# Splitting all 39 fields of an interaction network's second layer, and loading chunk 0 ahead of chunk 1

## The chip, the core and the metric

The kernel runs on one core of one Trainium2 chip. The metric is the device time in microseconds of that core; lower is better. Each time is a median of several runs, and one further run was recorded by the hardware profiler.

## The reference

The computation is two layers of field interactions, on `x_emb` of shape 512 x 39 x 16 (batch, fields, embedding). Each layer multiplies every row of its input with every field, element by element, and contracts the products with a weight matrix. The outputs are summed over the embedding.

```python
x = x_emb
outs = []
for W in (W0, W1):                       # 128 x 39*39, then 128 x 128*39
    last = x.shape[1]                    # 39, then 128
    inter = (x[:, :, None, :] * x_emb[:, None, :, :]).reshape(B, last * F, D)
    x = jnp.einsum('bid,hi->bhd', inter, W)
    outs.append(x.sum(axis=-1))
return jnp.concatenate(outs, axis=-1)    # 512 x 256
```

## The kernel before

The 512 x 16 columns (batch by embedding) are cut into 16 chunks of 512.

**First layer.** For each chunk, VectorE multiplies gathered rows of x with each other (`product(c, s)`, s = 0, 1, 2, two tiles of 128 x 512 each), TensorE multiplies the six product tiles with weights (`pairs(c, s)`), and `squares(c)` adds the squares of the fields. The squares of chunks 2 to 15 come by another way: GpSimd loads `x_sq`, ScalarE squares it (`square`), VectorE takes the rest (`low_squares`), and GpSimd's transfers place the pieces in `s_tile` (`place_squares`), for which `squares(2)` and later ones wait.

**Splitting.** A float32 matmul is replaced, from chunk 3 on, by three matmuls of type fp32r: ScalarE rounds an operand to a high part (`high`), VectorE subtracts it to get a low part (`low`), and TensorE multiplies high by high, high by low and low by high.

**Between the layers.** `x1_to_sbuf` copies a chunk's result out of PSUM, `turn_x1` transposes it on TensorE, `turned_to_sbuf` copies that out, `groups` contracts it with block-diagonal x over the embedding, and four `p_to_sbuf` copy the 128 x 39 x 512 tensor `p` out, a chunk at a time. Here the sum over the embedding is already made, so the second layer is a contraction of `p` with W1 over 39 fields.

**Second layer.** It accumulates in `out_acc[h]` for each half h of the batch (256 columns). Of the 39 fields, 3 (`PLAIN`) are multiplied in float32 by `layer1(h)`, L646 to L652, and 36 (`LATE`) are split: `late_w1_to_high` and `late_w1_to_low` split the weights in three pieces of 12 fields, `late_p_to_high` and `late_p_to_low` split p in 18 parts (nine for each half) of four fields, and `layer1_late(part)` issues twelve matmuls for each. The high parts of p lie in six buffers that reuse the memory of the first layer's operands, so the first of them has to wait until `pairs(15, 1)` is done (`step_done[1]`).

Every engine runs its own list in the order in which the code is written, and semaphores join the lists. ScalarE's list at the end is chunk 15's pass through the loop at L414, then L437 to L455; VectorE's is L564 to L571; TensorE's is L687 to L699. The loads at the start are issued by SyncE (L260 to L275) on one queue.

Of the kernel before, what the change touches and what calls it, by code (L numbers as in the profile page):

```python
# [13 lines left out]
F = 39  # L14
D = 16
H = 128
COLS = B * D
CW = 512
CHUNKS = COLS // CW
GROUP = P // D  # L20
GROUPS = CW // P
# [4 lines left out]
HALF = B // 2  # L26
# [5 lines left out]
XW = ROWS * CW  # L32
# [16 lines left out]

W1_PARTS = 13  # L50
WARM = 3
LATE = 36
PLAIN = F - LATE
LATE_W1 = 3
LF = 4
LATE_HALF = LATE // LF
LATE_PARTS = 2 * LATE_HALF
PART = LF * HALF

# [21 lines left out]
def build(nc, x_rows, x_groups, x_first, x_squares, identity, w0, w1, out):  # L81
    ctx = ExitStack()
    with ctx:
# [29 lines left out]

        with nc.sbuf_tensor("late", [P, XS * XW + 2 * SPLIT * CW + 4 * CW], F32R) as late:

            w1_high = [late[:, at:at + LATE // LATE_W1 * H] for at in (XW, 2 * XW, 0)]
            p_high = [late[:, at:at + PART].rearrange("p (j b) -> p j b", j=LF)
                      for at in range(XS * XW, XS * XW + 2 * SPLIT * CW + 4 * CW, PART)]
        assert LATE // LATE_W1 * H <= XW and 2 * SPLIT * CW % PART == 0 and (CHUNKS - 1) % XS == 0
        x_in = sb("x_in", [P, XS * XW])  # L120

        with nc.sbuf_tensor("early", [P, SPLIT * CW], F32) as early:
# [84 lines left out]
            return c >= WHOLE_PAIRS and (c - WHOLE_PAIRS) % 2 == 0  # L207

        def late_w1(part):
            n = LATE // LATE_W1 * H  # L210
            return slice(PLAIN * H + part * n, PLAIN * H + (part + 1) * n)

        def late_p(part):
            h, n = divmod(part, LATE_HALF)
            first = PLAIN + n * LF
            return slice(first, first + LF), slice(h * HALF, (h + 1) * HALF)

        @block.sync
        def _(sp):
# [39 lines left out]

            load_three(0)  # L260
            load_w0(0)
            load_three(1)
            load_fourth(0)
            load_w0(1)
            load_w0(2)
            load_fourth(1)
            sp.wait_ge(squares_zero, 1)
            sp.dma_start(sq_first[0:SQ, :, :], x_first[:, :].rearrange("p (c n) -> p c n", n=CW))\
# [23 lines left out]
        def _(pool):  # L292
# [21 lines left out]
            pool.memset(sq_first[:, :, :], 0.0).then_inc(squares_zero, 1)  # L314
            pool.memset(blocks[:, :, :, :, :], 0.0).then_inc(blocks_zero, 1)

            pool.wait_ge(w0_loaded[2], 16)
            load_squares(0)
            place_squares(WHOLE)
            load_squares(1)  # L320
# [6 lines left out]
        def _(act):  # L327
# [63 lines left out]
            def late_p_to_high(part):  # L391
                if part == 0:
                    act.wait_ge(step_done[1], CHUNKS)
                if part == 4:
# [19 lines left out]
            for c in range(2, CHUNKS):  # L414
                x1_to_sbuf(c - 1)
                if split_sixth(c):
                    high_sixth(c)
                if c == 2:
                    act.wait_ge(w0_summed, 3)
                    act.activation(w0_sixth_high[:, :], w0_whole[:, 1, :], ACT.Copy).then_inc(sixth_weights_high, 1)  # L420
                if c + 1 < CHUNKS:
                    high(c + 1, 0)
                    high(c + 1, 1)
                turned_to_sbuf(c - 1)
                if c == 2:

                    act.wait_ge(weights_low, 4)
                    act.wait_ge(step_done[1], WHOLE_PAIRS)
                for g in range(GROUPS):
                    p_to_sbuf(c - 2, g)  # L430
                if c + 2 == CHUNKS:
                    late_w1_to_high(0)
                elif c + 1 == CHUNKS:
                    late_w1_to_high(1)
                if c % PER_PIECE == 2 and c // PER_PIECE + 1 < PIECES:
                    square(c // PER_PIECE + 1)
            late_p_to_high(0)  # L437
            x1_to_sbuf(CHUNKS - 1)
            late_p_to_high(1)
            for g in range(GROUPS):  # L440
                p_to_sbuf(CHUNKS - 2, g)
            turned_to_sbuf(CHUNKS - 1)
            late_p_to_high(2)
            late_p_to_high(3)
            late_w1_to_high(2)
            late_p_to_high(4)
            late_p_to_high(5)
            for g in range(GROUPS):
                p_to_sbuf(CHUNKS - 1, g)
            for part in range(6, LATE_PARTS):  # L450
                if part == LATE_HALF:
                    act.wait_ge(p_out, GROUPS * CHUNKS)
                late_p_to_high(part)
# [4 lines left out]
        def _(dve):  # L458
# [70 lines left out]
            dve.memset(s_tile[:, :, :].bitcast(F32), 0.0).then_inc(places_zero, 1)  # L529
            product(0, 0)  # L530
            sum_w0(0)
            product(1, 0)
            product(0, 1)
            sum_w0(1)
            product(0, 2)
            sum_w0(2)
            product(1, 1)
            product(1, 2)
            product(2, 0)
# [6 lines left out]
            for c in range(2, CHUNKS):  # L546
# [14 lines left out]
                    late_w1_to_low(0)  # L561
                if c % PER_PIECE == 0 and c // PER_PIECE < PIECES:
                    low_squares(c // PER_PIECE)
            late_w1_to_low(1)  # L564
            late_p_to_low(0)
            late_p_to_low(1)
            late_p_to_low(2)
            late_p_to_low(3)
            late_w1_to_low(2)
            for part in range(4, LATE_PARTS):  # L570
                late_p_to_low(part)  # L571

        @block.tensor
        def _(pe):
# [68 lines left out]
                        if g > pair:  # L643
                            mm.then_inc(p_done, 1)

            def layer1(h):  # L646
                if h == 0:
                    pe.wait_ge(w1_loaded, 16 * W1_PARTS)
                pe.wait_ge(p_out, GROUPS * CHUNKS // 2 * (h + 1))
                for j in range(PLAIN):  # L650
                    pe.matmul(out_acc[h], w1_in[:, j * H:(j + 1) * H], p[:, j, h * HALF:(h + 1) * HALF],
                              start=(j == 0), stop=False)  # L652

            def layer1_late(part):
                (fields, rows), h = late_p(part), part // LATE_HALF
                pe.wait_ge(w1_low_done, part % LATE_HALF * LF * LATE_W1 // LATE + 1)
                pe.wait_ge(p_low_done, part + 1)
                for n, j in enumerate(range(fields.start, fields.stop)):
                    w_part, w_at = divmod(j - PLAIN, LATE // LATE_W1)
                    w_high = w1_high[w_part][:, w_at * H:(w_at + 1) * H]  # L660
                    high, low = p_high[part % len(p_high)][:, n, :], p_low[:, j, rows]
                    pe.matmul(out_acc[h], w_high, high, start=False, stop=False)  # L662
# [5 lines left out]
            for n in range(WARM):  # L668
                pe.matmul(x1_acc[1][:, :], x1[:, 0:P], x1[:, :], start=True, stop=True)
            pairs(0, 0)  # L670
            pairs(1, 0)
            pairs(0, 1)
            pairs(0, 2)
            squares(0)
            pairs(1, 1)
            turn_x1(0)
# [21 lines left out]
            for part in range(LATE_HALF, LATE_PARTS):  # L698
                layer1_late(part)  # L699


# [50 lines left out]
```

## Time and profile before

| | us |
|---|---|
| median of 3 runs | 151.03 (150.72 to 151.19) |
| the profiled execution's own time | 151.3 |
| its span in the profile | 149.2 |
| TensorE busy | 143.2 (96% of the span) |
| VectorE busy | 123.9 (83%) |
| ScalarE busy | 99.7 (67%) |
| GpSimd busy | 27.5 (18%) |
| SyncE's queue q1, share of 16 DMA engines | 44.6% |

The profile's times count from the start of the span. PE is TensorE, DVE is VectorE, ACT is ScalarE, POOL is GpSimd, SP is SyncE; L651 is line 651 of the kernel. A float32 matmul shows as two records, an fp32r matmul as one. Durations of neighbouring instructions overlap by a little under 0.1 us, so the cost of one in a row of them is read from start to start. The ends of matmuls are modelled, so the same holds for TensorE.

### The profile page before, as it was taken

The page shows a single profiled execution, that of the slowest core. Times are in us where ns is not written, and L with a number is a line of the kernel's source. Part 1 is how long each engine was busy: PE and PEld are TensorE (multiplying, and loading weights), DVE is VectorE, ACT ScalarE, POOL GpSimd, SP SyncE. Part 2 cuts the span into 40 slices and gives each one's busy share as a digit, 9 for nine tenths or more (in the row PEclk, how much of TensorE's full clock was granted, in tenths as well). Part 3 has the DMA queues.
Part 4 walks back from the last instruction along what each step waited for, and adds up shares of the span by engine and source line. Part 5 has one row for each costly group of instructions (what it writes and reads, how often), then busy time and mean ns, then how long its engine had stood idle before and what let it go on. Part 6 is the DMA issues. An engine that isn't in the chain of part 4 may idle for free.

```text
span 149.2 us, 2264 instructions
## 1 busy us (share of the span) xinstructions
PE 143.2 (96%) x823; PEld 104.8 (70%) x823; DVE 123.9 (83%) x117; ACT 99.7 (67%) x169; POOL 27.5 (18%) x53
## 2 busy tenths in 40 slices
PE   6989999999999999999999999999999799999993
PEld 3234446668687767868786776778677699999992
DVE  3477879799999999998999999999863799999500
ACT  3104255777788895698849599685949999985301
POOL 8001045310441404405043040312000000000000
PEclk9999999999999999999999999999999999999999
DMA  4999989796968769684958868224000001000101
GB/s 153 348 357 320 357 344 287 242 311 178 293 208 315 209 277 289 205 329 119 354 156 308 275 192 321 103 62 134 0 0 2 0 4 70 0 4 0 35 0 35
DMA packets 9994, 26.85 MB, mean 180 GB/s; under 512 B 2732, under 2 KB 5804, under 8 KB 8192
## 3 DMA queue, kind: packets, MB, share of 16 engines
q1 hardware_dynamic: 7568, 22.31, 44.6%
q0 software_dynamic: 2416, 4.41, 9.4%
q8 instruction: 6, 0.10, 0.3%
q14 instruction: 4, 0.03, 0.1%
HBM read 23.09 MB, written 0.52 MB: 158 GB/s over the span
## 4 chain that ended last, share of the span: by engine, by line
PE 88%; DMA 4%; DVE 3%; ACT 2%; issue 1%; SPq 1%; ACTq 0%
PE x_acc L588 21%; PE p_acc L641 13%; PE x_acc L603 8%; PE x_acc L602 8%; PE x_acc L601 8%; PE turned L627 4%; DMA x_in<-x_rows 4%; PE x_acc L617 3%; PE out_acc L662 3%; PE x_acc L664 3%; PE x_acc L663 3%; PE x_acc L662 3%; PE out_acc L663 3%; PE out_acc L664 3%; DVE w_low L518 1%; ACT p L366 1%
## 5 line engine op out<-in xcount | busy, mean ns | idle before, releaser
L475 DVE TENSOR_TENSOR z<-x_in 128x1024 f32<-128x1024 f32 x31 | 37.7, 1223 | 6.6 <-DMA x_in<-x_rows 3.3
L343 ACT ACTIVATE z_high<-z 128x1024 fp32r<-128x1024 f32 x26 | 27.5, 1057 | 19.7 <-DVE z L475 19.5
L480 DVE TENSOR_TENSOR z_low<-z,z_high 128x1024 fp32r<-128x1024 f32 x26 | 31.4, 1222 | 0.0
L311 POOL DMA_DIRECT2D s_tile<-sq_high x28 | 14.2, 514 | 65.1 <-PE x_acc L617 30.6
L588 PE MATMUL x_acc<-z_whole,w_whole 128*128 128x512 f32 x50 | 25.5, 621 | 0.0
L366 ACT ACTIVATE p<-p_acc 128x320 f32<-128x320 f32 x64 | 22.7, 453 | 0.0
L523 DVE TENSOR_TENSOR p_low<-p,late 128x1024 fp32r<-128x1024 f32 x18 | 21.0, 1220 | 1.6 <-ACT late L400 1.5
L641 PE MATMUL p_acc<-blocks,x1t 64*128 64x160 f32 x256 | 21.7, 309 | 0.0
L603 PE MATMUL x_acc<-z_high,w_low 128*128 128x512 f32 x52 | 20.4, 392 | 0.0
L602 PE MATMUL x_acc<-z_low,w_high 128*128 128x512 f32 x52 | 20.4, 391 | 0.0
L601 PE MATMUL x_acc<-z_high,w_high 128*128 128x512 f32 x52 | 20.3, 390 | 0.0
L641 PEld LDWEIGHTS p_acc<-blocks,x1t 64*128 64x128 f32 x256 | 17.9, 186 | 2.9 <-issue 2.7
L400 ACT ACTIVATE late<-p 128x1024 fp32r<-128x1024 f32 x18 | 18.3, 1139 | 2.3 <-PE x_acc L664 2.3
L475 DVE TENSOR_TENSOR z_whole<-x_in 128x1024 f32<-128x1024 f32 x16 | 19.5, 1218 | 0.0
L588 PEld LDWEIGHTS x_acc<-z_whole,w_whole 128*128 128x128 f32 x50 | 8.3, 189 | 7.2 <-issue 7.2
L601 PEld LDWEIGHTS x_acc<-z_high,w_high 128*128 128x128 f32 x52 | 9.8, 188 | 3.4 <-issue 1.4
L602 PEld LDWEIGHTS x_acc<-z_low,w_high 128*128 128x128 f32 x52 | 9.8, 188 | 2.2
L662 PE MATMUL out_acc<-late 128*128 128x256 f32 x36 | 10.4, 289 | 0.9 <-DVE p_low L523 0.9
L603 PEld LDWEIGHTS x_acc<-z_high,w_low 128*128 128x128 f32 x52 | 9.8, 188 | 2.1
L354 ACT ACTIVATE x<-x_acc 128x512 f32<-128x512 f32 x16 | 10.0, 624 | 1.8 <-PE x_acc L617 1.8
L360 ACT ACTIVATE x1t<-turned 128x512 f32<-128x512 f32 x16 | 9.4, 587 | 1.9 <-PE p_acc L641 1.9
L662 PE MATMUL x_acc<-late 128*128 128x256 f32 x36 | 10.4, 288 | 0.0
(64 smaller groups left out, 208.8 us busy)
## 6 DMA issues: line engine op xcount, KB each, us to landing
x_in<-x_rows SPq DMA_DIRECT2D x14, 1024.0 KB, 5.7
w_in<-w SPq DMA_DIRECT2D x13, 192.0 KB, 6.3
s_tile<-sq_high POOLq DMA_DIRECT2D x28, 72.0 KB, 2.2
x_in<-x_rows SPq DMA_DIRECT2D x2, 768.0 KB, 5.5
blocks<-x_groups SPq DMA_DIRECT2D x64, 20.0 KB, 2.5
x_sq<-x_squares POOLq DMA_DIRECT2D x5, 256.0 KB, 6.6
s_tile<-sq_low POOLq DMA_DIRECT2D x14, 72.0 KB, 5.1
landed<-w SPq DMA_DIRECT2D x2, 256.0 KB, 6.2
```

Source lines behind the costliest of these rows:

```text
L343: act.activation(z_high[:, tiles, :], z[:, tiles, :], ACT.Copy).then_inc(high_done[s], 1)
L366: act.activation(to, p_acc[n].rearrange("p (g b j) -> p j g b", g=2, b=IN_HALF), ACT.Copy)\
L400: act.activation(p_high[part % len(p_high)], p[:, *late_p(part)], ACT.Copy)\
L475: dve.tensor_tensor(to, second, first, ALU.mult).then_inc(product_done[s], 1)
L480: dve.tensor_tensor(z_low[:, tiles, :], z[:, tiles, :], z_high[:, tiles, :].bitcast(F32), ALU.subtract).then_inc(low_done[s], 1)
L523: dve.tensor_tensor(p_low[:, *late_p(part)], p[:, *late_p(part)], p_high[part % len(p_high)].bitcast(F32), ALU.subtract)\
L588: mm = pe.matmul(acc, weights, moving, start=(t == 0), stop=False)
L601: pe.matmul(acc, w0_high[:, t, :], z_high[:, t, :], start=(t == 0), stop=False)
L602: pe.matmul(acc, w0_high[:, t, :], z_low[:, t, :], start=False, stop=False)
L603: mm = pe.matmul(acc, w0_low[:, t, :], z_high[:, t, :], start=False, stop=False)
L641: mm = pe.matmul(p_acc[pair + n][:, acc_at], x1t[rows, at], blocks[rows, :, c % SLOTS, g, :], start=True, stop=True)
L662: pe.matmul(out_acc[h], w_high, high, start=False, stop=False)
```

## The change

All 39 fields are split, so `layer1` and `PLAIN` are gone. The weights are split in three pieces of 13 fields, p in 26 parts (thirteen for each half) of three fields, so each part is 128 x 768 instead of 128 x 1024, and there are eight buffers for high parts. The first three parts' high parts are made inside the pass of chunk 15, ahead of `turned_to_sbuf(14)`. At the start, chunk 1's first 768 KB are loaded after the whole of chunk 0, and VectorE and TensorE take all of chunk 0 before chunk 1. GpSimd's first load then waits for chunk 1's 768 KB instead of the last piece of W0.

```diff
-LATE = 36
-PLAIN = F - LATE
 LATE_W1 = 3
-LF = 4
-LATE_HALF = LATE // LF
+LF = 3
+LATE_HALF = F // LF
...
         def late_w1(part):
-            n = LATE // LATE_W1 * H
-            return slice(PLAIN * H + part * n, PLAIN * H + (part + 1) * n)
+            n = F // LATE_W1 * H
+            return slice(part * n, (part + 1) * n)
...
             load_three(0)
             load_w0(0)
-            load_three(1)
             load_fourth(0)
             load_w0(1)
             load_w0(2)
+            load_three(1)
             load_fourth(1)
...
-            pool.wait_ge(w0_loaded[2], 16)
+            pool.wait_ge(first_loaded[1], 16)
             load_squares(0)
...
                     high(c + 1, 1)
+                else:
+                    for part in range(3):
+                        late_p_to_high(part)
                 turned_to_sbuf(c - 1)
...
                 if c + 2 == CHUNKS:
                     late_w1_to_high(0)
-                elif c + 1 == CHUNKS:
-                    late_w1_to_high(1)
...
-            late_p_to_high(0)
             x1_to_sbuf(CHUNKS - 1)
-            late_p_to_high(1)
+            late_w1_to_high(1)
             for g in range(GROUPS):
                 p_to_sbuf(CHUNKS - 2, g)
             turned_to_sbuf(CHUNKS - 1)
-            late_p_to_high(2)
-            late_p_to_high(3)
+            for part in range(3, 8):
+                late_p_to_high(part)
             late_w1_to_high(2)
-            late_p_to_high(4)
-            late_p_to_high(5)
+            late_p_to_high(8)
+            late_p_to_high(9)
             for g in range(GROUPS):
                 p_to_sbuf(CHUNKS - 1, g)
-            for part in range(6, LATE_PARTS):
+            for part in range(10, LATE_PARTS):
...
             product(0, 0)
             sum_w0(0)
-            product(1, 0)
             product(0, 1)
             sum_w0(1)
             product(0, 2)
             sum_w0(2)
+            product(1, 0)
             product(1, 1)
...
+            for part in range(3):
+                late_p_to_low(part)
             late_w1_to_low(1)
-            late_p_to_low(0)
-            late_p_to_low(1)
-            late_p_to_low(2)
-            late_p_to_low(3)
+            for part in range(3, 8):
+                late_p_to_low(part)
             late_w1_to_low(2)
-            for part in range(4, LATE_PARTS):
+            for part in range(8, LATE_PARTS):
                 late_p_to_low(part)
...
-            def layer1(h):
-                if h == 0:
-                    pe.wait_ge(w1_loaded, 16 * W1_PARTS)
-                pe.wait_ge(p_out, GROUPS * CHUNKS // 2 * (h + 1))
-                for j in range(PLAIN):
-                    pe.matmul(out_acc[h], w1_in[:, j * H:(j + 1) * H], p[:, j, h * HALF:(h + 1) * HALF],
-                              start=(j == 0), stop=False)
-
             def layer1_late(part):
                 (fields, rows), h = late_p(part), part // LATE_HALF
-                pe.wait_ge(w1_low_done, part % LATE_HALF * LF * LATE_W1 // LATE + 1)
+
+                pe.wait_ge(w1_low_done, (fields.stop - 1) * LATE_W1 // F + 1)
...
             pairs(0, 0)
-            pairs(1, 0)
             pairs(0, 1)
             pairs(0, 2)
+            pairs(1, 0)
             squares(0)
...
             groups(CHUNKS - 2, 0)
             groups(CHUNKS - 2, 2)
-            layer1(0)
             turn_x1(CHUNKS - 1)
-            layer1_late(0)
-            layer1_late(1)
+            for part in range(3):
+                layer1_late(part)
             groups(CHUNKS - 1, 0)
             groups(CHUNKS - 1, 2)
-            for part in range(2, LATE_HALF):
-                layer1_late(part)
-            layer1(1)
-            for part in range(LATE_HALF, LATE_PARTS):
+            for part in range(3, LATE_PARTS):
                 layer1_late(part)
```

Three places show how the lists stand. The first is ScalarE's list from `high_sixth(15)` on. `late<-p` is `late_p_to_high`, `late<-w_in` is `late_w1_to_high`, `x1t` is `turned_to_sbuf`, `p<-p_acc` is `p_to_sbuf`, and `x<-x_acc` is `x1_to_sbuf`. Before:

```order
L348 ACTIVATE sixth_high<-z_whole 128x512
L360 ACTIVATE x1t<-turned 128x512
L366 ACTIVATE p<-p_acc 128x40x2x4 x4
L389 ACTIVATE late<-w_in 128x1536
L400 ACTIVATE late<-p 128x1024
L354 ACTIVATE x<-x_acc 128x512
L400 ACTIVATE late<-p 128x1024
L366 ACTIVATE p<-p_acc 128x40x2x4 x4
L360 ACTIVATE x1t<-turned 128x512
L400 ACTIVATE late<-p 128x1024 x2
L389 ACTIVATE late<-w_in 128x1536
L400 ACTIVATE late<-p 128x1024 x2
```

And with the change, whose lines lie three further up:

```order
L345 ACTIVATE sixth_high<-z_whole 128x512
L397 ACTIVATE late<-p 128x768 x3
L357 ACTIVATE x1t<-turned 128x512
L363 ACTIVATE p<-p_acc 128x40x2x4 x4
L351 ACTIVATE x<-x_acc 128x512
L386 ACTIVATE late<-w_in 128x1664
L363 ACTIVATE p<-p_acc 128x40x2x4 x4
L357 ACTIVATE x1t<-turned 128x512
L397 ACTIVATE late<-p 128x768 x5
L386 ACTIVATE late<-w_in 128x1664
L397 ACTIVATE late<-p 128x768 x2
L363 ACTIVATE p<-p_acc 128x40x2x4 x4
```

Three high parts now stand ahead of the copy of the turned chunk 14, the second piece of the weights has moved behind the copy of chunk 15's result, and five parts instead of two stand ahead of the third piece.

The second place is the end of VectorE's list, from `low_sixth(15)` on; `w_low` is `late_w1_to_low` and `p_low` is `late_p_to_low`. Before:

```order
L485 TENSOR_TENSOR sixth_low<-z_whole,sixth_high 128x512
L518 TENSOR_TENSOR w_low<-w_in,late 128x1536 x2
L523 TENSOR_TENSOR p_low<-p,late 128x4x256 x4
L518 TENSOR_TENSOR w_low<-w_in,late 128x1536
L523 TENSOR_TENSOR p_low<-p,late 128x4x256 x14
```

With the change:

```order
L482 TENSOR_TENSOR sixth_low<-z_whole,sixth_high 128x512
L515 TENSOR_TENSOR w_low<-w_in,late 128x1664
L520 TENSOR_TENSOR p_low<-p,late 128x3x256 x3
L515 TENSOR_TENSOR w_low<-w_in,late 128x1664
L520 TENSOR_TENSOR p_low<-p,late 128x3x256 x5
L515 TENSOR_TENSOR w_low<-w_in,late 128x1664
L520 TENSOR_TENSOR p_low<-p,late 128x3x256 x18
```

Three low parts now stand between the first and the second piece of the weights.

The third place is the start of SyncE's queue. `x_in` of width 1536 is `load_three` (768 KB), of width 512 `load_fourth` (256 KB), and `landed<-w` is `load_w0` (256, 256 and 384 KB). Before:

```order
L251 DMA x_in<-x_rows 128x1536
L248 DMA landed<-w 128x512
L251 DMA x_in<-x_rows 128x1536
L254 DMA x_in<-x_rows 128x512
L248 DMA landed<-w 128x512
L248 DMA landed<-w 128x768
L254 DMA x_in<-x_rows 128x512
```

With the change:

```order
L248 DMA x_in<-x_rows 128x1536
L245 DMA landed<-w 128x512
L251 DMA x_in<-x_rows 128x512
L245 DMA landed<-w 128x512
L245 DMA landed<-w 128x768
L248 DMA x_in<-x_rows 128x1536
L251 DMA x_in<-x_rows 128x512
```

Chunk 1's wide load has moved from third to sixth; behind the six of them the same bytes have been asked for.

## Rows read from the trace of the kernel before

**Rows 1.** Busy time by stretch: window, length, busy us of each engine, clock, DMA.
```profile
30.00:100.00 70.00, 70.00 (x407) 51.41 (x405) 68.57 (x64) 54.19 (x99) 16.84 (x33) 1.00 0.72 239
110.00:120.00 10.00, 8.91 (x69) 6.95 (x66) 6.06 (x5) 8.86 (x16) 0.00 (x0) 1.00 0.01 2
```

**Rows 2.** The chain that ended last, at the end: start, length, engine, output, line.
```profile
109.28 0.44 PE turned L627 x4
...
117.49 0.35 PE out_acc L662
...
120.59 1.29 PE p_acc L641 x16
...
132.34 1.30 PE x_acc L651 x6
...
146.47 0.13 PE x_acc L664
```

**Rows 3.** TensorE in order of time, behind chunk 15's pairs.
```profile
112.92 1.36 PE L641 MATMUL p_acc<-blocks,x1t 64*128 64x160 f32 x16
```

**Rows 4.** ScalarE in order of time, at the end; in brackets the idle time before.
```profile
111.14 0.60 ACT L360 ACTIVATE x1t<-turned 128x512 f32<-128x512 f32 x1 [1.94 <-PE p_acc L641]
111.63 1.42 ACT L366 ACTIVATE p<-p_acc 128x320 f32<-128x320 f32 x4
112.90 1.52 ACT L389 ACTIVATE late<-w_in 128x1536 fp32r<-128x1536 f32 x1
114.27 1.09 ACT L400 ACTIVATE late<-p 128x1024 fp32r<-128x1024 f32 x1
115.22 0.63 ACT L354 ACTIVATE x<-x_acc 128x512 f32<-128x512 f32 x1
115.70 1.10 ACT L400 ACTIVATE late<-p 128x1024 fp32r<-128x1024 f32 x1
```

**Rows 5.** VectorE in order of time, at the end.
```profile
109.24 0.69 DVE L485 TENSOR_TENSOR sixth_low<-z_whole,sixth_high 128x512 fp32r<-128x512 f32 x1 [1.81 <-ACT sixth_high L348]
109.85 1.75 DVE L518 TENSOR_TENSOR w_low<-w_in,late 128x1536 fp32r<-128x1536 f32 x1
...
116.12 2.35 DVE L523 TENSOR_TENSOR p_low<-p,late 128x1024 fp32r<-128x1024 f32 x2
...
121.88 1.76 DVE L518 TENSOR_TENSOR w_low<-w_in,late 128x1536 fp32r<-128x1536 f32 x1
123.56 13.91 DVE L523 TENSOR_TENSOR p_low<-p,late 128x1024 fp32r<-128x1024 f32 x12
```

**Rows 6.** The chain that ended last, at the start and at squares(2) and squares(4).
```profile
1.65 6.54 DMA x_in<-x_rows
...
8.21 1.24 DVE early L475
...
9.49 5.42 PE x_acc L588 x12
...
27.57 0.48 PE x_acc L617
...
40.96 0.23 PE x_acc L617
```

**Rows 7.** ScalarE in order of time, the first squares of x_sq.
```profile
18.33 0.63 ACT L334 ACTIVATE sq<-x_sq 128x512 f32<-128x512 f32 x1 [1.93 <-DMA x_sq<-x_squares]
18.87 0.61 ACT L335 ACTIVATE sq_high<-x_sq 128x512 fp32r<-128x512 f32 x1
```

**Rows 8.** GpSimd in order of time, its first load and the last placing for chunk 2.
```profile
11.55 0.70 POOL L297 DMA_DIRECT2D x_sq<-x_squares  x1 [7.69 <-DMA landed<-w]
...
21.81 0.51 POOL L311 DMA_DIRECT2D s_tile<-sq_low  x1
```

**Rows 9.** DMA issues at 3.1 and at 21.8 us: KB, us from issue to landing.
```profile
landed<-w SPq DMA_DIRECT2D x1, 384.0 KB, 8.0
...
s_tile<-sq_low POOLq DMA_DIRECT2D x1, 72.0 KB, 5.7
```

More of the change, by code:

```diff
@@ L114, in build @@
         with nc.sbuf_tensor("late", [P, XS * XW + 2 * SPLIT * CW + 4 * CW], F32R) as late:
-            w1_high = [late[:, at:at + LATE // LATE_W1 * H] for at in (XW, 2 * XW, 0)]
+            w1_high = [late[:, at:at + F // LATE_W1 * H] for at in (XW, 2 * XW, 0)]
             p_high = [late[:, at:at + PART].rearrange("p (j b) -> p j b", j=LF)
                       for at in range(XS * XW, XS * XW + 2 * SPLIT * CW + 4 * CW, PART)]
-        assert LATE // LATE_W1 * H <= XW and 2 * SPLIT * CW % PART == 0 and (CHUNKS - 1) % XS == 0
+        assert F // LATE_W1 * H <= XW and (CHUNKS - 1) % XS == 0
         x_in = sb("x_in", [P, XS * XW])
@@ L209, in late_w1 @@
         def late_w1(part):
-            n = LATE // LATE_W1 * H
-            return slice(PLAIN * H + part * n, PLAIN * H + (part + 1) * n)
+            n = F // LATE_W1 * H
+            return slice(part * n, (part + 1) * n)
         def late_p(part):
             h, n = divmod(part, LATE_HALF)
-            first = PLAIN + n * LF
-            return slice(first, first + LF), slice(h * HALF, (h + 1) * HALF)
+            return slice(n * LF, (n + 1) * LF), slice(h * HALF, (h + 1) * HALF)
         @block.sync
@@ L393, in late_p_to_high @@
                     act.wait_ge(step_done[1], CHUNKS)
-                if part == 4:
+                if part == 5:
                     for k in range(2):
@@ L644, in groups @@
                             mm.then_inc(p_done, 1)
-            def layer1(h):
-                if h == 0:
-                    pe.wait_ge(w1_loaded, 16 * W1_PARTS)
-                pe.wait_ge(p_out, GROUPS * CHUNKS // 2 * (h + 1))
-                for j in range(PLAIN):
-                    pe.matmul(out_acc[h], w1_in[:, j * H:(j + 1) * H], p[:, j, h * HALF:(h + 1) * HALF],
-                              start=(j == 0), stop=False)
             def layer1_late(part):
                 (fields, rows), h = late_p(part), part // LATE_HALF
-                pe.wait_ge(w1_low_done, part % LATE_HALF * LF * LATE_W1 // LATE + 1)
+                pe.wait_ge(w1_low_done, (fields.stop - 1) * LATE_W1 // F + 1)
+                if part == 0:
+                    pe.wait_ge(p_out, GROUPS * CHUNKS // 2)
+                elif part == LATE_HALF:
+                    pe.wait_ge(p_out, GROUPS * CHUNKS)
                 pe.wait_ge(p_low_done, part + 1)
                 for n, j in enumerate(range(fields.start, fields.stop)):
-                    w_part, w_at = divmod(j - PLAIN, LATE // LATE_W1)
+                    w_part, w_at = divmod(j, F // LATE_W1)
                     w_high = w1_high[w_part][:, w_at * H:(w_at + 1) * H]
                     high, low = p_high[part % len(p_high)][:, n, :], p_low[:, j, rows]
-                    pe.matmul(out_acc[h], w_high, high, start=False, stop=False)
+                    pe.matmul(out_acc[h], w_high, high, start=(j == 0), stop=False)
                     pe.matmul(out_acc[h], w_high, low, start=False, stop=False)
```

## The prediction

> **What bounds the kernel now.** I read the busy time by stretch first. From 30 to 100 us TensorE is busy for all of the 70 us at a granted clock of 1.00, which is 2.4 GHz; only TensorE's work counts there, and the change leaves that stretch's work as it is. From 110 to 120 us TensorE has a gap: 8.91 of 10 us [rows 1]. So the two places to look at are the ends of the program, which the change edits. I then read the chain of waits at the end, and the lists of the three engines beside it in order of time.
>
> At the end, TensorE begins `groups(14)` at 112.92 [rows 3] and the first late part at 117.49 [rows 2]. Between them it has only `groups(14)` (1.29), `layer1(0)` (1.30, like the `layer1(1)` of the row at 132.34) and the turn of chunk 15 (0.44): 3.03 of 4.57 us. It idles 1.54 us, for the low part of p's first part. That low part waits on VectorE behind the second piece of the weights, whose high part ScalarE makes only at 112.90 [rows 4], though ScalarE sat idle for 1.94 us before 111.14 [rows 4]. From there a late matmul costs 0.12 us: the 108 of the second half take from 133.64 to 146.60 [rows 2]. Two smaller losses follow from the same rows: parts 0 and 1 (24 matmuls, 2.88 us) last from 117.49 to 120.59, 0.22 more, and parts 2 to 8 (84, 10.08 us) from 121.88 to 132.34, 0.38 more. In all 2.14 us of idle TensorE behind 112.92.
>
> At the start, chunk 1's load lands at 8.19 (1.65 + 6.54), VectorE makes its products until 9.45, and TensorE goes on at 9.49 [rows 6]. From there TensorE has work until `squares(2)`, which takes 0.48 us in the chain at 27.57 where the same step takes 0.23 at 40.96 [rows 6]: it waited 0.25 us there for `s_tile`. That wait has a chain of its own: GpSimd's load of `x_sq` at 11.55, behind the last piece of W0 [rows 8], which lands at about 3.1 + 8.0 = 11.1 [rows 9]; ScalarE's squares when it lands, at 18.33 [rows 7]; the last placing issued at 21.81 [rows 8], which lands 5.7 us later [rows 9], at 27.5.
>
> **The start, step by step.** TensorE could win up to the hole ahead of 9.49. But `squares(2)` still waits for `s_tile`, and nothing in that chain follows TensorE. Its trigger is now chunk 1's wide load. Six loads stand ahead of the trigger or are it, in both orders the same 768 + 256 + 768 + 256 + 256 + 384 KB, so I take its landing at the same 11.1 and `s_tile` at the same 27.5. Does TensorE get there in time? Chunk 1's products then start at 11.1 and end 1.24 later, at 12.4. Until then TensorE does the four float32 matmuls of `pairs(0, 1)` and `pairs(0, 2)`, which stood behind 9.49 before. One costs 0.90 us (12 records, six matmuls, in 5.42 [rows 6]), so four cost 3.6. What lies between `pairs(1, 0)` and `squares(2)` is 27.57 - 9.49 - 3.6 = 14.5 us, and 12.4 + 14.5 = 26.9, about 0.6 before 27.5. So the start is worth **0**: the hole moves to `squares(2)`. Ends: if the trigger lands 0.5 us earlier or later, `s_tile` and the rest move by 0.5.
>
> **The end, step by step.** First the new prices. ScalarE, from start to start: 0.95 for 1024 elements and 1.37 for 1536 [rows 4], that is 0.105 for 128 elements, so 768 costs 0.74 and 1664 costs 1.48 (a squaring of 512 at 0.54 [rows 7] lies on the same line). VectorE: 0.61 for 512, 1.16 for 1024 (13.91 / 12), 1.68 for 1536 [rows 5]; so 768 costs 0.885 and 1664 costs 1.81. An instruction's end lies about 0.1 behind the start of the next one, and a high part is taken up 0.06 behind its end; a low part was used 0.15 behind its end (116.12 + 1.22, and 117.49 on TensorE [rows 2, 5]). All these are read before the change; the shapes of 768 and 1664 are not in the trace and lie between or next to shapes that are.
>
> ScalarE, without a pause from the end of `pairs(15, 1)`, which is where the turn starts, 109.28 [rows 2]: parts 0 to 2 (2.22) from 109.36 to 111.58, `turned_to_sbuf(14)` (0.49) to 112.07, four copies of p (1.27) to 113.34, `x1_to_sbuf(15)` (0.48) to 113.82, second weights (1.48) to 115.30, copies of p to 116.57, `turned_to_sbuf(15)` to 117.06, parts 3 to 7 (3.70) to 120.76, third weights to 122.24, parts 8 and 9 to 123.72, copies of p to 124.99, then the rest. The copy of turned chunk 14 starts 0.44 later than before (111.58 for 111.14); its cover is that TensorE is busy with chunk 15's last pairs until 112.9 [rows 3], while the copy ends at 112.2 and the first two copies of p at 112.85. Without that cover each 0.1 us would move TensorE's end by 0.1.
>
> VectorE: first weights 109.85 to 111.66, parts 0 to 2 to 114.3 (the low parts done at 112.6, 113.5, 114.4), second weights 115.5 (behind ScalarE) to 117.3, parts 3 to 7 from 117.97 to 122.40, third weights 122.46 to 124.27 (their high part is done at 122.40, so both are just ready), part 8 done at 125.23, then one part each 0.885.
>
> TensorE: `groups(14)` 112.92 to 114.21, turn to 114.65, parts 0 to 2 at once (27 x 0.12 = 3.24) to 117.89, `groups(15)` (turned chunk ready at 117.2) to 119.18, parts 3 to 7 (5 x 1.08) to 124.58, then a wait for part 8's low part, 125.23 + 0.15 = **125.38**: 0.80 idle. From there a part costs TensorE 1.08, ScalarE 0.74 and VectorE 0.885, so it never waits again: 18 parts x 1.08 = 19.44, end at **144.82**. Before, the end was 146.60. The gain is 1.78. Cross-check: 2.14 us of idle time go and 0.80 come; and `layer1`'s two 1.30 give way to 18 matmuls of 0.12 (2.16), 0.44 less; 2.14 - 0.80 + 0.44 = 1.78. Behind the last matmul nothing changes.
>
> Bounds: with no wait at part 8 the gain is 2.58. ScalarE's stream of some twenty instructions and VectorE's eight decide part 8; 0.03 us more on each is 0.6 more wait, so 1.2 is the lower end for small errors. W1's loads, the eight buffers and the sixteenth chunk's placings cost nothing: all have been done or freed long before they are asked for (ScalarE needs a buffer again 8 parts later, 8.6 us on TensorE against 5.9 on itself).
>
> **Sum.** The profiled execution took 151.3 for a span of 149.2; 0 at the start and -1.78 at the end make 149.5. The median of the runs is 0.27 below the profiled one, so 151.03 - 1.78 = **149.25**. A change of 0.3% is 0.45 us, about what a measurement of this kernel can tell from none.
>
> **The rivals.**
> 1. Part 8 is not waited for, or `s_tile` comes earlier. ScalarE and VectorE would have to run 0.8 us ahead of my sum, or the trigger to land 0.5 earlier. Time: 151.03 - 2.58 = 148.45 for the one, 148.75 for the other. Against it: ScalarE has no pause in my list.
> 2. The start costs. If the wide load as sixth lands 0.5 to 1 us behind where W0's last piece did, `s_tile` comes at 28.0 to 28.5, and TensorE, with nothing else to do in its list, moves by that: 149.7 to 150.2, say 149.9. The landings of loads of one size in the queue do differ, so this can't be excluded.
> 3. The end gains nothing, because ScalarE's list is too long ahead of the third weights. If a rounding of 768 costs it 0.95 like one of 1024, it reaches them at 122.44, their low part is there at 125.95, part 8 at 126.91, and the end is 127.06 + 19.44 = 146.50: 150.9. Against it: the line through 512, 1024 and 1536 in its rows.
> 4. It gets slower, because a piece's price hangs on the instruction and not on its elements. If 768 elements cost both engines what 1024 do, 0.95 and 1.16, VectorE's parts 3 to 7 end at 124.6, the third weights at 126.4, part 8 at 127.6. And from there VectorE sets the pace, 17 x 1.16, so the last part is ready at 147.3 and the end is 148.55, 1.95 later: 153.0. It decides when a 768-wide subtraction costs over 1.08. The rows speak against it: 512, 1024 and 1536 elements lie on a line with some 0.06 us of fixed cost [rows 5].
>
> The Trainium skill, "VectorE: DVE Perf Modes", section on the TRN2 errata, speaks for rival 4: operations that read SBUF pay a fixed latency per instruction, so that many small tiles pay it many times. This trace agrees that there is such a cost and puts it at 0.06 us a subtraction, 0.5 us for eight more, which VectorE has to spare.
>
> **Chances.** Forecast 0.50, rival 1 0.18, rival 2 0.18, rival 3 0.09, rival 4 0.05. Faster by over 0.3%: the forecast, rivals 1 and 2, that is 0.86. Rival 3 at 150.9 is within 0.3%: 0.08, with some of it given to slower, 0.06.  Leaving out rival 4 and most of rival 3 above, and little below, the range is 148.3 to 150.3.
>
> **What would show it.** In the changed kernel's profile: TensorE's first late part at about 114.7 instead of 117.49, straight behind the turn; one wait of some 0.8 us near 125, for a low part of p on VectorE, and none behind it; subtractions of 768 at 0.88 apart and roundings at 0.74; no float32 matmul in the second layer. At the start, the hole ahead of chunk 1 gone, and a wait for `s_tile` at `squares(2)` of some 0.8 us instead of 0.25, with chunk 3's pairs at the same 28.0 as before. I am wrong if chunk 3 starts over 0.3 us off that, if `groups(14)` starts late, or if a late part waits behind 126.

## The result, and the profile after

The changed kernel takes **150.57 us** (median of 13 runs, 149.79 to 154.19), beside 151.16 of the kernel before on the same chip (13 runs, 150.72 to 151.84). The ratio is 0.9948, 95% interval 0.9929 to 0.9967: faster by 0.59 us, where 1.78 was forecast, and the time lies just outside the range. Two long executions of the changed kernel (152.29, and 154.19 at a lower granted clock) are left out of the ratio. The profiled execution took 150.78 for a span of 148.6, so against its counterpart (151.3, 149.2) it is 0.52 faster.

The busy time by stretch comes first. The columns are those of [rows 1]; the third stretch is new.

```profile
30.00:100.00 70.00, 69.94 (x406) 51.29 (x405) 67.88 (x63) 54.17 (x97) 17.67 (x35) 1.00 0.73 240
110.00:120.00 10.00, 10.00 (x87) 8.32 (x87) 7.92 (x8) 9.96 (x19) 0.00 (x0) 1.00 0.01 2
120.00:130.00 10.00, 9.70 (x83) 9.36 (x81) 10.00 (x12) 10.00 (x16) 0.00 (x0) 1.00 0.07 26
```

The gap between 110 and 120 is closed (10.00 busy for 8.91), and what is left of it, 0.30, lies behind 120. From 30 to 100 us nothing has changed (69.94 for 70.00). So the end did what it was to do, and the loss must be ahead of 30 us. There I read the chain that ended last: start, length, engine, output, line (`issue` is time in which nothing that the profile shows was waited for).

```profile
11.61 7.67 DMA x_sq<-x_squares
...
19.84 0.62 ACT sq_high L332
...
21.77 1.02 POOL s_tile L308 x2
22.79 5.68 DMA s_tile<-sq_low
28.47 0.04 issue
28.52 0.50 PE x_acc L614
...
42.10 0.23 PE x_acc L614
...
110.18 0.24 PE x_acc L600
110.42 0.02 issue
110.45 1.77 ACT late L397 x3
...
119.07 4.43 DVE p_low L520 x5
123.50 1.88 DVE w_low L515
125.38 0.88 DVE p_low L520
126.26 0.14 issue
126.40 0.36 PE out_acc L656
...
145.95 0.13 PE x_acc L658
```

Before, the chain at the start ran through chunk 1's load and TensorE [rows 6]. Now it runs through GpSimd's first load, ScalarE's squares, and the last placing. `squares(2)` begins at 28.52; in [rows 6] its step is at 27.57. `squares(4)` is at 42.10 for 40.96, and `pairs(15, 1)` ends at 110.42 for 109.28 [rows 2]: the first layer is 1.14 us late as a whole, 0.95 of it at `squares(2)`.

These are the instructions of that stretch in order of time: SyncE's issue of chunk 3's load, GpSimd's first load and last placing, ScalarE's first squares, and TensorE at `squares(2)`. The bracket gives the idle time before, and what ended it.

```profile
9.96 0.35 SPq L225 DMA_DIRECT2D x_in<-x_rows  x1
11.61 0.71 POOL L294 DMA_DIRECT2D x_sq<-x_squares  x1 [7.75 <-DMA x_in<-x_rows]
...
22.79 0.51 POOL L308 DMA_DIRECT2D s_tile<-sq_low  x1
...
28.52 0.50 PE L614 MATMUL x_acc<-s_tile,w_high 128*128 128x512 f32 x1 [1.26 <-DMA s_tile<-sq_low]
```

The trigger is where it was put: `x_sq` is issued at 11.61, for 11.55 in [rows 8]. But it lands 7.67 later, at 19.28, and ScalarE starts at 19.30 where [rows 7] have 18.33: 6.78 became 7.67. The last placing moves from 21.81 [rows 8] to 22.79, its own 5.68 is the 5.7 of [rows 9], and TensorE, which reaches `squares(2)` at 28.52 - 1.26 = 27.26, waits 1.26 us. What has changed beside the transfer is chunk 3's load (1 MB). It is the first `load_x` that waits for a product: it fills chunk 0's buffer, and so waits until chunk 0's second and third products have been made from it. They are now made earlier, so it is issued at 9.96, ahead of `x_sq`. In the kernel before it came behind it:

```profile
12.13 0.35 SPq L228 DMA_DIRECT2D x_in<-x_rows  x1
```

The last view of the changed kernel is the end in order of time: VectorE and ScalarE, which answer to [rows 4, 5], and TensorE, which answers to [rows 2].

```profile
112.86 2.69 DVE L520 TENSOR_TENSOR p_low<-p,late 128x768 fp32r<-128x768 f32 x3
115.76 0.36 PE L656 MATMUL out_acc<-late 128*128 128x256 f32 x1
116.55 1.89 DVE L515 TENSOR_TENSOR w_low<-w_in,late 128x1664 fp32r<-128x1664 f32 x1 [1.00 <-ACT late L386]
...
125.30 15.72 DVE L520 TENSOR_TENSOR p_low<-p,late 128x768 fp32r<-128x768 f32 x18
125.82 0.28 PE L658 MATMUL out_acc<-late,w_low 128*128 128x256 f32 x1
126.00 11.23 ACT L397 ACTIVATE late<-p 128x768 fp32r<-128x768 f32 x15
126.40 0.36 PE L656 MATMUL out_acc<-late 128*128 128x256 f32 x1 [0.30 <-DVE p_low L520]
```

The new shapes cost what was taken: 15.72 / 18 = 0.87 a low part, 11.23 / 15 = 0.75 a high part. The first late part stands at 115.76, straight behind the turn. The only wait behind it that ends on VectorE is the one for part 8: the last matmul of part 7 starts at 125.82 and costs 0.12, so TensorE stood for 0.46 us before 126.40 (the bracket counts from a modelled end).

### The profile page after: what moved, and what is told of

It is laid out like the page before. It is cut to its first block, busy times and chain, and to the rows that moved or that the text cites. A ratio compares the mean times of both kernels' runs of the same rounds, so it can differ in the third digit from the quotient of the medians.

```text
span 148.6 us, 2299 instructions
## 1 busy us (share of the span) xinstructions
PE 142.3 (96%) x829; PEld 104.7 (70%) x829; DVE 126.1 (85%) x125; ACT 101.7 (68%) x177; POOL 27.5 (19%) x53
## 4 chain that ended last, share of the span: by engine, by line
PE 68%; DMA 9%; ACT 5%; DVE 5%; issue 2%; POOL 1%; ACTq 0%
PE x_acc L585 12%; PE p_acc L638 10%; PE x_acc L600 8%; PE x_acc L599 8%; PE x_acc L598 8%; DMA x_sq<-x_squares 5%; DMA s_tile<-sq_low 4%; PE turned L624 4%; DVE p_low L520 4%; PE x_acc L658 3%; PE x_acc L657 3%; PE x_acc L656 3%; PE x_acc L614 2%; ACT late L397 2%; ACT p L363 2%
## 5 line engine op out<-in xcount | busy, mean ns | idle before, releaser
L340 ACT ACTIVATE z_high<-z 128x1024 fp32r<-128x1024 f32 x26 | 27.5, 1058 | 20.0 <-DVE z L472 19.7
L520 DVE TENSOR_TENSOR p_low<-p,late 128x768 fp32r<-128x768 f32 x26 | 22.8, 948 | 0.6 <-ACT late L397 0.6
L397 ACT ACTIVATE late<-p 128x768 fp32r<-128x768 f32 x26 | 19.9, 925 | 0.3 <-PE x_acc L658 0.2
L656 PE MATMUL out_acc<-late 128*128 128x256 f32 x39 | 11.3, 289 | 0.3 <-DVE p_low L520 0.3
L656 PE MATMUL x_acc<-late 128*128 128x256 f32 x39 | 11.0, 283 | 0.0
L657 PE MATMUL x_acc<-p_low,late 128*128 128x256 f32 x39 | 11.0, 283 | 0.0
L658 PE MATMUL x_acc<-late,w_low 128*128 128x256 f32 x39 | 11.0, 283 | 0.0
```

What stands on the lines that cost most here:

```text
L340: act.activation(z_high[:, tiles, :], z[:, tiles, :], ACT.Copy).then_inc(high_done[s], 1)
L520: dve.tensor_tensor(p_low[:, *late_p(part)], p[:, *late_p(part)], p_high[part % len(p_high)].bitcast(F32), ALU.subtract)\
L656: pe.matmul(out_acc[h], w_high, high, start=(j == 0), stop=False)
```

## The experiments

Three theories stood at first, and the expectations name them by letters. **A**: chunk 3's load, which is issued earlier, makes `x_sq` slower, and so `s_tile` late. **B**: `x_sq` is slower because of its new trigger, or because of chunk 1's wide load beside it, and not because of chunk 3's. **C**: the late landing in one profile was chance, the start costs nothing, and the end gains only 0.6. All kernels compute the whole reference.

**The halves apart.** `e1_start_only` is the kernel before with the new order of loads, products, pairs and trigger, and nothing else. `e2_end_only` is the changed kernel with the start of before.

```diff
             load_w0(0)
+            load_three(1)
             load_fourth(0)
             load_w0(1)
             load_w0(2)
-            load_three(1)
             load_fourth(1)
...
-            pool.wait_ge(first_loaded[1], 16)
+            pool.wait_ge(w0_loaded[2], 16)
...
             sum_w0(0)
+            product(1, 0)
...
             sum_w0(2)
-            product(1, 0)
...
             pairs(0, 0)
+            pairs(1, 0)
             pairs(0, 1)
             pairs(0, 2)
-            pairs(1, 0)
```

(That is the edit of `e2_end_only`; `e1_start_only` makes the opposite one in the kernel before.)

> The kernel before with the new start alone (order of the loads, of the products and of the pairs, GpSimd's trigger). Theory A: chunk 3's load, issued at 9.96 instead of 12.13, fills a gap in SyncE's queue at 14 to 16 us in which x_sq was moved before; x_sq and so s_tile come about 0.9 us later. Then this is 0.9 to 1.1 slower than before, 152.1, with squares(2) at about 28.5 and a wait of over 1 us there. Theory C: the landing in one profile was chance, the start costs nothing and the end gains only 0.6: then this is within 0.2 of before, 151.2.

> The changed kernel with the start of before (the end alone). Theory A: 1.6 to 1.8 faster than before, 149.4 to 149.5, squares(2) at 27.6 as before. Theory C: the end gains only 0.6, 150.6.

Measured: the start alone 152.17 (12 runs, 151.39 to 154.36, ratio 1.0065, 1.0035 to 1.0094), **1.02 slower** than the 151.15 beside it; the end alone 149.41 (4 runs within 0.2 us, ratio 0.9885, 0.9867 to 0.9903), **1.74 faster**. The two add up to -0.72, and -0.59 was measured of both together; with runs of the start as far apart as these, that the sum fits so well is in part luck. So the end is worth what was forecast, the start costs, and C is out. In the end alone, `x_sq` took 6.2 us and TensorE did not wait at `squares(2)`.

The profile of the start alone shows a second thing. These are GpSimd's first load there, and TensorE at the first use of chunk 1's products.

```profile
12.72 0.71 POOL L297 DMA_DIRECT2D x_sq<-x_squares  x1 [8.86 <-DMA x_in<-x_rows]
...
13.72 1.98 PE L588 MATMUL x_acc<-early,landed 128*128 128x512 f32 x4 [0.72 <-DVE early L475]
```

In this execution the trigger itself is late, 12.72 for 11.61: chunk 1's wide load, now sixth, was taken up by VectorE only at 12.44 (11.33 in the changed kernel's profile). That is what rival 2 of the prediction spoke of. Chunk 3's load was issued ahead of `x_sq` here too, at 10.55, and `x_sq` took 7.2, so that `squares(2)` started at 29.00. Most of the delay here is the trigger's, and the median on A's 152.1 does not speak for A alone. Each of the six kernels with the new order of loads that ran more than once has some executions 1.5 us and more above its shortest; the runs of the end alone lie within 0.2. That a late wide load is what lengthens them is argued from the two profiles that show one (the other follows).

**Take the neighbour away.** `e3_hold_chunk3` is the changed kernel, and SyncE holds chunk 3's load until chunk 1's first product is also made (`product(1, 0)`, the second to raise `product_done[0]`), so that it comes at 12 to 14 us again.

```diff
             fill_blocks(0)
+            sp.wait_ge(product_done[0], 2)
             load_x(XS)
```

> The changed kernel, but SyncE holds chunk 3's load until chunk 1's first products are made (one more wait in front of it), so it is issued at about 12.6 as late as before, or a little later. Theory A: x_sq lands by 18.5 again and squares(2) runs at 27.6 or earlier: 149.4 to 149.7. Theory B: x_sq is late because of its new trigger or of chunk 1's wide load beside it, not because of chunk 3: no change, 150.6, x_sq lands at 19.3.

It took 149.09 (6 runs, 148.82 to 151.02, ratio 0.9897, 0.9855 to 0.9939), 1.48 under the changed kernel's own median; four of the six runs (148.82 to 149.11) lie below every run of the changed kernel (149.79 at least). But the profiled execution was the one of 151.02, with the wide load at 12.82, so its profile can't be set beside the changed kernel's. One more execution of the same kernel was taken at the end:

> Another look at e3, whose profiled execution was one with chunk 1's wide load at 12.8. If that load lands by 11.5 this time: theory A says x_sq in under 7 us from its issue, squares(2) at 27.4 or earlier and 149.1; theory B says x_sq in 7.7 and 150.6.

It took 148.99, and here the wide load was taken up at 11.20, as in the changed kernel's profile (11.33). SyncE and GpSimd in order of time:

```profile
11.47 0.71 POOL L295 DMA_DIRECT2D x_sq<-x_squares  x1 [7.61 <-DMA x_in<-x_rows]
12.45 0.35 SPq L225 DMA_DIRECT2D x_in<-x_rows  x1
...
20.80 0.51 POOL L309 DMA_DIRECT2D s_tile<-sq_low  x1
...
27.02 0.50 PE L615 MATMUL x_acc<-s_tile,w_high 128*128 128x512 f32 x1
```

The trigger is the same within 0.14, chunk 3's load is 2.49 later, and `x_sq` lands 5.85 after its issue instead of 7.67. The last placing goes out at 20.80, and `squares(2)` starts at 27.02 without a wait that the profile shows. The DMA queues between 14 and 16 us show the place (q1 is SyncE's, q0 GpSimd's; packets, MB, share of 16 engines, which can pass 100%). First the changed kernel:

```profile
q1 hardware_dynamic: 328, 0.62, 111.9%
```

In that stretch it has no row for q0: GpSimd's queue moves nothing. With chunk 3's load held:

```profile
q1 hardware_dynamic: 268, 0.37, 68.9%
q0 software_dynamic: 73, 0.25, 44.7%
```

Nearly all of `x_sq` (0.25 MB) goes then. In the changed kernel it goes behind 16 (0.23 MB up to 18, 0.04 up to 20). This settles A, and rules B out, for the profiled execution: same trigger, same landing of the wide load, and the one load issued earlier is the only edit between them. The size is less certain than the cause. Over all profiles in which `x_sq` was issued between 11 and 13.2 us, it took 5.85 to 7.0 where it came ahead of chunk 3's load, and 7.2 and 7.67 where it came behind. The Trainium skill, "DMA: Bandwidth & Descriptors", section "Issuing engines are not separate DMA queues", has it that transfers started by different engines run on the same 16 DMA engines and interleave. The trace agrees from 16 to 18 us, where the changed kernel's queues both move data (0.45 MB on q1, 0.23 on q0); from 14 to 16 it shows one queue having them alone, and why is not shown.

**Trigger earlier.** `e4_early_squares` leaves chunk 3's load early and puts GpSimd's trigger back on W0's last piece.

```diff
-            pool.wait_ge(first_loaded[1], 16)
+            pool.wait_ge(w0_loaded[2], 16)
```

> The changed kernel with GpSimd's trigger put back to the last piece of W0, which now lands at about 9.0, so x_sq is issued 2.5 us earlier. Theories A and B: x_sq has its share of the DMA engines with chunk 1's loads, lands before 17, squares(2) no longer waits for s_tile and TensorE's hole at the start is a gain: 148.7 to 149.2. If x_sq only moves when SyncE's queue is empty, it lands at 19 all the same: 150.6.

149.12 (6 runs, 148.89 to 150.72, ratio 0.9896, 0.9855 to 0.9936). In the profile, `x_sq` is issued at 8.84, takes 7.2 us and lands at 16.07; `squares(2)` starts at 26.76 without a wait. So the slow `x_sq` is harmless here, as it starts early: what costs is the landing of `s_tile`, not the crowding itself. Two of the six runs are at 150.6 and 150.7, so the spread of the new load order is not cured by that.

**Hold it for longer.** `e6_squares_first` has SyncE hold chunk 3's load until `x_sq` has landed.

```diff
             fill_blocks(0)
+            sp.wait_ge(x_sq_loaded, 16)
             load_x(XS)
```

> The changed kernel, but SyncE holds chunk 3's load until x_sq has landed, so nothing new enters its queue while x_sq is moved. Theory A: x_sq lands within 6 us of its issue, squares(2) does not wait or by under 0.3 us, and the median is 148.8 to 149.3, with some executions 1.6 above that where chunk 1's wide load lands late. Theory B: x_sq takes over 7 us as in the changed kernel, 150.6.

A miss: 150.08 (12 runs, 149.2 to 151.91, ratio 0.9938, 0.9912 to 0.9963). The chain at the start tells why:

```profile
11.46 5.95 DMA x_sq<-x_squares
...
19.89 1.02 POOL s_tile L309 x2
20.91 7.07 DMA s_tile<-sq_low
27.98 0.04 issue
28.02 0.50 PE x_acc L615
```

`x_sq` is as quick as A says (5.95). But chunks 3 and 4 are now both issued at 17.42 and later, and the last placing, which goes out at 20.91, takes 7.07 instead of 5.68. By this trace the crowding had moved to the next link of the same chain; no run changed that link alone.

**Crowd it with something else.** `e5_crowd` is the end alone, with five of W1's pieces (960 KB) issued ahead of chunk 3's load, from 9.48 on, which is where chunk 3's load stands in the changed kernel.

```diff
             fill_blocks(0)
+            for part in range(5):
+                load_w1(part)
             load_x(XS)
...
-                if c - 2 < W1_PARTS:
+                if 5 <= c - 2 < W1_PARTS:
                     load_w1(c - 2)
```

> The end alone (start of before, 149.41 measured) with five of W1's thirteen loads (960 KB) issued ahead of chunk 3's load instead of later, so that SyncE's queue has no gap at 14 to 16 us. Nothing else is moved. Theory A (the gap is what x_sq is moved in): x_sq lands 0.8 to 1.5 later, near 18.5 to 19, squares(2) waits and runs near 28.3 to 28.8: 150.2 to 150.9. Theory B (it is the order of chunk 1's load and the trigger): no change, 149.4.

The time came out slower, 151.25 (12 runs, 150.78 to 151.89, ratio 1.0014, 0.9996 to 1.0031), 1.84 over the end alone and 0.35 over the top of what A gave. But not at A's place: `x_sq`, issued at 11.29, took only 6.58. It is the placings that came late; `squares(2)` started at 28.73:

```profile
28.73 0.50 PE L616 MATMUL x_acc<-s_tile,w_high 128*128 128x512 f32 x1 [1.07 <-DMA s_tile<-sq_low]
```

So the bytes ahead alone do not say which of GpSimd's transfers is delayed. W1's pieces have 1.5 KB in each partition, a chunk has 8 KB. The Trainium skill, "DMA: Bandwidth & Descriptors", section "Queues, rings and completion order", says that an engine drains a whole packet of one queue before it turns to the next, by which large pieces would hold the other queue up for longer. That would fit the pair of runs; no run here changed the size of the pieces alone, and it is argued, not shown.

**The loads alone back.** `e9_old_loads` is the changed kernel with SyncE's loads and the trigger in the order of before; products and pairs keep the new one.

```diff
             load_w0(0)
+            load_three(1)
             load_fourth(0)
...
-            load_three(1)
             load_fourth(1)
...
-            pool.wait_ge(first_loaded[1], 16)
+            pool.wait_ge(w0_loaded[2], 16)
```

> The changed kernel with SyncE's loads and GpSimd's trigger in the order of before; the products and pairs stay in the new order. If what costs at the start is the order of the loads (chunk 1's wide load late in some executions, x_sq beside chunk 3's load), the spread of the runs goes (all within 0.5) and the time is near that of the end alone, 149.2 to 149.7. If it is the order of the products, which frees chunk 3's load earlier, it stays at 150.3 or more.

150.65 (12 runs, ratio 0.9982, 0.9957 to 1.0007). The spread is gone (150.36 to 150.86, and one at 152.5), and putting the trigger alone back had not cured it, so it belongs to the order of the loads. Chunk 3's load was issued at 12.14, as before, so this run does not test A. The time is 1.24 over the end alone for a reason that no theory had: with chunk 1's wide load third again, chunk 0's narrow load lands only at 9.33, and chunk 0 now comes first on VectorE, which waits 2.58 for it; W0's second piece is summed behind that, and TensorE waits.

```profile
11.06 1.96 PE L585 MATMUL x_acc<-z,landed 128*128 128x512 f32 x4 [1.97 <-DVE landed L494]
```

**The end: which edit carries it.** `e8_first_parts_late` is the end alone with the first three parts of p (and the second piece of the weights) back where they stood before. ScalarE's side of it (VectorE again makes the second piece's low part ahead of all parts of p):

```diff
-                else:
-                    for part in range(3):
-                        late_p_to_high(part)
                 turned_to_sbuf(c - 1)
...
+                elif c + 1 == CHUNKS:
+                    late_w1_to_high(1)
...
+            late_p_to_high(0)
             x1_to_sbuf(CHUNKS - 1)
-            late_w1_to_high(1)
+            late_p_to_high(1)
+            late_p_to_high(2)
```

> The end alone (149.41 measured) with the first three parts put back behind the second weights and behind chunk 14's copies, in the order of before; all 39 fields stay split in parts of three. By the sum of the prediction, with its prices: first late part at 117.5 as before, third weights on VectorE to 126.0, part 8 at 127.15, last matmul at 146.6: 151.1, all of the gain gone, since the shorter matmul work is lost in the wait for part 8. Rival: the end's gain is owed to the split of all fields and the finer parts, and the early parts give only some of it: 149.9 to 150.6.

153.36 (6 runs, 151.67 to 153.9, ratio 1.0133, 1.0089 to 1.0177). The expectation of 151.1 was missed by 0.6 in the shortest run. These places carry more than the whole gain of the end: without them 2.3 to 2.6 us are lost in the two shortest runs (151.67, 152.04), and 3.6 to 4.5 in the others. TensorE in order of time shows two idle stretches, 2.56 us in all:

```profile
116.17 0.63 PE L623 MATMUL turned<-ident,x 128*128 128x128 f32 x4 [1.61 <-ACT x L351]
117.74 0.51 PE L655 MATMUL out_acc<-late 128*128 128x256 f32 x1 [0.95 <-DVE p_low L521]
```

and the chain behind them shows what was not expected, matmuls that start 0.21 us apart and then 0.12 (the last section takes this up):

```profile
118.25 0.22 PE out_acc L656
...
121.03 0.21 PE out_acc L657
121.24 0.16 PE out_acc L655
121.40 0.12 PE out_acc L656
```

**A version that beats both.** `e7_weights_early` is the end alone with the pieces of the weights made one place earlier each, behind a semaphore for each piece's loads, so that part 8 has nothing to wait for. ScalarE's side of it (VectorE's list follows it):

```diff
-        w1_loaded = sem("w1_loaded")
+        w1_loaded = [sem(f"w1_loaded{k}") for k in range(LATE_W1)]
...
+                if c + 2 == CHUNKS:
+                    late_w1_to_high(0)
                 if c + 1 < CHUNKS:
...
                 if c + 2 == CHUNKS:
-                    late_w1_to_high(0)
+                    late_w1_to_high(1)
...
             x1_to_sbuf(CHUNKS - 1)
-            late_w1_to_high(1)
+            late_w1_to_high(2)
...
-            late_w1_to_high(2)
             late_p_to_high(8)
```

> The end alone (149.41 measured) with W1's loads on three semaphores and its three pieces made earlier: the first in ScalarE's pause of chunk 14's pass and VectorE's pause at its end, the second at the end of that pass, the third where the second was. If TensorE's wait of 0.8 us for part 8 is owed to the third weights ahead of it on both engines, the wait goes and nothing takes its place: 148.5 to 148.8. If VectorE or ScalarE is late by itself, or the pieces in chunk 14's pass hold up TensorE: 149.4 or more.

148.88 (5 runs, 148.64 to 149.43, ratio 0.9864, 0.9845 to 0.9883): 0.53 under the end alone, or 0.41 when each is taken against the kernel before on its own chip (151.03 and 151.15). The chain of its tail is TensorE alone, up to the last matmul:

```profile
144.09 0.13 PE x_acc L657
144.24 0.38 ACT x_sum L401
```

In the end alone that matmul was at 144.64. So the remaining wait was worth about the 0.46 us that it showed.

`e10_both` puts the same edit on `e4_early_squares`.

> The start of e4 (new order, GpSimd's trigger on the last piece of W0) with W1's pieces made earlier as in e7. If the two gains add (0.5 at the start where chunk 1's load isn't late, 0.5 at the end), 148.3 to 148.5, and some executions 1.6 above; if the end gains nothing more, 148.9.

Its shortest execution is the shortest of all, 148.40, but the six spread from there to 151.65 (median 149.86). The old start with the early weights (median 148.88) is the better kernel, because it repeats.

## Why the prediction was wrong

The sign held, the size did not: -0.59 for -1.78. **The start** is the step that failed. It said that six loads of the same bytes stand ahead of the trigger, so that `x_sq` is issued at the same time and `s_tile` lands at the same 27.5; the start was to be worth 0, and it costs about 1 us: 1.02 by itself and 1.16 with the new end (150.57 - 149.41). The first half of the step held in the profiled execution (11.61 for 11.55). The second did not: the trigger fixes when `x_sq` starts, not how long it takes. The step counted the loads ahead of the trigger, and missed one that the edit moves without naming it: chunk 3's load follows chunk 0's products by a semaphore, and came 2.17 us earlier (9.96 for 12.13). `x_sq` took 0.89 longer for it, `s_tile` came 0.95 later, and TensorE with it. With that load held, the same trigger gives 149.09 (and 148.99 in the profiled execution). The prediction's own sign of being wrong came: chunk 3's pairs start at 29.02 (28.52 + 0.50), not at 28.0, and the wait at `squares(2)` was 1.26, not 0.8.

TensorE's own arrival at `squares(2)`, forecast at 26.9, was 27.26, and `squares(2)` started at 27.02 in the kernel with the load held; so the reasoning that the hole moves from 9.49 to `squares(2)` held. But the 27.5 for `s_tile` was not a floor: without the crowding it came by 27.02. In that kernel the start is worth about -0.3 (149.09 beside 149.41 on the same chip).

**Rival 2** had the sign, the place and the landing (`s_tile` at 28.0 to 28.5; it came at 28.47), but a late trigger for its cause and a time of 150.2 at most. Its landing came out by luck, as the trigger was on time. That cause is real in other executions, as in the profile of the start alone (12.72). Where both causes come together its price is too small: 29.00 at `squares(2)` there.

**The end** held, by the runs: -1.74 against -1.78. By the trace, counted from the end of `pairs(15, 1)`, it was 146.60 - 109.28 = 37.32 before and 146.08 - 110.42 = 35.66 after, 1.66. The first late part came 5.34 behind that point (5.37 forecast), and part 8 at 15.98 (16.10 forecast). The wait ahead of it was mis-sized, 0.46 for 0.80: TensorE came there 0.22 later than forecast (parts 0 to 2 took 3.40 for 3.24, parts 3 to 7 5.49 for 5.40), and VectorE 0.12 earlier. The 18 parts behind it took 19.68 for 19.44. None of them waited. So the sum comes within 0.12 in part because two small errors, 0.12 too late and 0.24 too short, have opposite signs. The idle time that the prediction read ahead of part 0 also had a second cause: of the 1.09 us that the trace of before shows there, 0.22 stood ahead of the turn and ended on ScalarE's copy of chunk 15's result, not on the low part.

**The prices** of 768 elements, read off a line through neighbouring shapes, held: 0.87 for 0.885, 0.75 for 0.74. So rivals 3 and 4 did not come about. **Rival 1** (no wait at part 8) is what the early weights made of the kernel, on the old start: 2.15 less than the kernel before (151.03 to 148.88), where 2.58 was forecast, 0.41 of it beyond the 1.74 of the end alone.

**The cross-check** in the prediction could not catch the error, as it covered the end alone. What it lacked was the list of every transfer whose gate moves: each `load_x` waits for a product, and VectorE's list had been reordered.

## What to carry to other kernels

When an edit makes an engine finish something earlier, list the loads that wait for it: they will be issued earlier too, and run beside whatever is short and late at that point. A trigger that stays where it was says nothing about the landing; price the transfer by what else is queued in its window. Where a chain of small transfers ends in a wait, two ways helped equally here: starting it earlier (149.12), and holding the neighbour back for some 2.5 us (149.09). Holding it until the first link had landed gave a large part of that back (150.08); by its trace the neighbour then met the next link.

## What the runs showed of the hardware

**One load that lags.** With the wide load sixth, it landed at 10.7 to 11.3 in five profiles and at 12.4 and 12.8 in two. In those two, one (start alone) and four (chunk 3's load held, first run) of the sixteen shares in which the load reports its end came 1.0 to 2.3 us behind the rest. No profile of a kernel with the old order of loads shows it: there the last share came by 8.33. What holds those shares up stays open; no run isolated it.

**TensorE's clock behind idle time.** In `e8_first_parts_late`, behind 2.56 us of idle time in two pieces, 256-column matmuls came 0.21 apart until 121.24 and 0.12 from there on; the stretch shows a granted clock of 0.82 (the last column but two):

```profile
118.00:127.00 9.00, 9.00 (x68) 8.70 (x68) 8.29 (x9) 9.00 (x17) 0.00 (x0) 0.82 0.01 2
```

Nearly twice the pitch fits the level of 1.2 GHz, against 2.4. Some sixteen matmuls at 0.09 more are 1.5 us, so in this execution the idle time just ahead of the tail cost more than its own length. It did not in every one: the four runs of this kernel with a granted clock of 0.989 over the span took 153.02 to 153.9, the two at 0.999 and 1.00 took 151.67 and 152.04. The kernel before, idle for 1.09 us in the same place (8.91 busy of 10 [rows 1]), kept 1.00.
